# Taking arithmetic off GpSimd in a two-layer attention and expert kernel, and moving dense steps ahead of the final sums

### Which function is being tuned?

```python
x = x + _L0_xattn_ref(_layernorm(x), ctx, ctx, Wh, wg_w, wo_w, gamma, beta)   # attention of the first layer
x = x + _L0_ffn_ref(_layernorm(x), w_gate, w1, w3, w2)     # 8 experts, 2 chosen a token
x = x + _L1_xattn_ref(_layernorm(x), ctx, ctx)             # the second attention
x = x + _L1_ffn_ref(_layernorm(x), ...)                    # 64 experts, 6 chosen, a shared one

# _L1_xattn_ref(q, k, v), S = 128 tokens, width 256
scaled = jnp.einsum('bsd,bse->bde', q, k) * scale
attn = jax.nn.softmax(scaled, axis=1)
out = jnp.einsum('bde,bse->bsd', attn, v)

# _L1_ffn_ref: x [2048, 256]
y_s, g_s = jnp.split(x_flat @ w_shared_up, 2, axis=-1)
shared = silu(g_s) * y_s @ w_shared_down
scores = sigmoid(x_flat @ w_gate)
_, topk_idx = top_k(scores, 6)
w = take_along_axis(scores, topk_idx); w = w / w.sum(-1)
oh = one_hot(flat_e, 64)
pos = cumsum(oh, axis=0)[own expert] - 1     # place of a choice in its expert
valid = pos < 128                            # an expert takes 128 tokens
out = shared + sum over the valid choices of w * (silu(g_r) * v_r) @ w_down[e]
```

### What was edited?

- GpSimd's constants for the last block move ahead of the first gathers; its multiplications there (weights, shared product, `t` half of `code`) go to ScalarE (`q_scale`, `q_codes`) and VectorE (`hs`), and the mask product goes. The 128x6144 `irep1` iota goes: VectorE compares with the constant of the first expert block, in two halves.
- The counting matrix has -CHOSEN on its diagonal, so that a chosen expert's count is marked as such and the product of keys and mask goes.
- The dense up weights are loaded during the first expert block and split (ScalarE high, VectorE low) at its end, before VectorE's first sum for the attention.
- The moments before the second attention are taken in two parts: tiles 0 to 3, then 4 to 15, whose sums and statistics stand among the attention's first tiles. The attention's loops on ScalarE and VectorE are unrolled.
- The plan keeps four dense steps behind the sparse ones instead of three, all ahead of the sums; the last result is added just before the last sum.

```diff
...
+CHOSEN = 1 << 18
...
 HOTS = 2
+HALF = HB * TOP1 // HOTS
 NG = 4
 FIRST = 3
-LAST = 3
+LAST = 4
 
...
+    mo = [Steps(sem(f"moments{i}"), MOMENTS, len(n)) for i, n in enumerate(PARTS)]
+    mo_sd = [Steps(sem(f"moments_sdev{i}"), "sd", len(n)) for i, n in enumerate(PARTS)]
...
-        while done < NB * GD - 1:
+        while done < NB * GD:
             yield from step(done)
             done += 1
         for g in range(NB):
             yield "sum", (1, g)
-        yield from step(done)
+        for g in range(NB - 1):
+            yield "sum", (0, g)
         yield "result", NB - 1
-        for g in range(NB):
-            yield "sum", (0, g)
+        yield "sum", (0, NB - 1)
...
+        after(sp, r_pe)
+        for u in range(2):
+            sp.wait_ge(d_st[u], 16 * (B // 2))
+        sp.dma_start(wup_raw[:].rearrange("p g e k v h -> p (g e) (k v h)"),
+                     wup[0:ND].rearrange("e (p k) n -> p e (k n)", k=KD)).then_inc(got_wd, 16)
...
-        sp.dma_start(wup_raw[:].rearrange("p g e k v h -> p (g e) (k v h)"),
-                     wup[0:ND].rearrange("e (p k) n -> p e (k n)", k=KD)).then_inc(got_wd, 16)
...
-
-        for n in range(W1_PARTS):
-            k, v = n // 2, n % 2
-            pool.wait_ge(w1_hi.sem, w1_hi.at(n, "hi"))
-            pool.tensor_tensor(wup_d[1][:, :, k, v, :, :], wup_raw[:, :, :, k, v, :],
-                               wup_d[0][:, :, k, v, :, :].bitcast(F32), ALU.subtract).then_inc(w1_lo.step("lo"), 1)
-
...
-        pool.iota(ebase[:, :], [[CODE, NS]], base=CODE + 1, channel_multiplier=0,
+        pool.iota(ebase[:, :], [[CODE, NS]], base=CODE, channel_multiplier=0,
...
-        pool.iota(irep1[:, :, :], [[1, P], [0, HB * TOP1]], base=1, channel_multiplier=0,
-                  allow_small_or_imprecise_dtypes=True).then_inc(p_const.step("irep"), 1)
...
-        def w_weigh(h):
-            sig = octet(wt1, h)
-            pool.wait_ge(q_act.sem, q_act.at(0, f"sig{h}"))
-            pool.wait_ge(q_w.sem, q_w.at(h, "rsum"))
-            pool.tensor_tensor(sig, sig, octet(sums[:, 1], h).unsqueeze(2).to_broadcast([P, HB, E1]), ALU.mult
-                               ).then_inc(q_pw.step("w"), 1)
-            pool.wait_ge(q_pw.sem, q_pw.at(h, "w"))
-            pool.wait_ge(q_top.sem, q_top.at(h, "mask"))
-            pool.tensor_tensor(sig, sig, octet(mask1, h), ALU.mult).then_inc(q_pw.step("wt"), 1)
-            pool.wait_ge(q_act.sem, q_act.at(0, f"silu{h}"))
-            shared = octet(lgs, h)[:, :, E1:GS]
-            pool.tensor_tensor(octet(hw, h)[:, :, 0:HS], shared[:, :, HS:2 * HS], shared[:, :, 0:HS], ALU.mult
-                               ).then_inc(q_pw.step("hs"), 1)
-
-        def w_places(h):
...
-            if what == "sums":
-                w_weigh(i)
-            elif what == "codes":
-                w_places(i)
-            elif what == "gather":
...
+            act.wait_ge(mo[i].sem, mo[i].at(n, "var"))
+            act.activation(sdev[:, a:b], mom[:, 4, a:b], ACT.Sqrt, bias=eps[:, e:e + 1], scale=1.0 / D
+                           ).then_inc(mo_sd[i].step("sd"), 1)
...
         after(act, e_dn, *e_wlo)
+        act.wait_ge(got_wd, 16)
+        for n in range(W1_PARTS):
+            k, v = n // 2, n % 2
+            act.activation(wup_d[0][:, :, k, v, :, :], wup_raw[:, :, :, k, v, :], ACT.Copy
+                           ).then_inc(w1_hi.step("hi"), 1)
...
-        after(act, e_ys, f_add)
-        pipeline(act, B, (1, g_scale), (0, g_expo), (0, w1_high), peel=W1_FROM + W1_PARTS + 1)
+        def g_sdev(t):
+            if t == YG - 1:
+                sdev_all(1, 0, 1)
+
+        after(act, e_ys)
+        act.wait_ge(f_add.sem, f_add.at(YG // 2 - 1, "x"))
+        unrolled(B, (0, g_sdev), (1, g_scale), (0, g_expo))
...
+        def q_scale(h):
+            act.wait_ge(q_w.sem, q_w.at(h, "rsum"))
+            for j in range(HB):
+                t = h * HB + j
+                act.activation(wt1[:, t, :], wt1[:, t, :], ACT.Copy, scale=sums[:, 1, t:t + 1]
+                               ).then_inc(q_wt.step(f"w{j}"), 1)
+
         def q_codes(h):
-            act.wait_ge(q_key.sem, q_key.at(h, "hot"))
+            act.wait_ge(q_key.sem, q_key.at(h, "hot1"))
             if h > 0:
                 act.wait_ge(q_tab.sem, q_tab.at(h - 1, "tab"))
+            act.activation(code[:, :, 1, :], hot[:, :, :].rearrange("p e n -> p n e"), ACT.Copy, scale=spare[:, 1:2]
+                           ).then_inc(q_code.step("t"), 1)
             for j in range(HB):
                 n = slice(j * TOP1, (j + 1) * TOP1)
...
+            elif what == "sums":
+                q_scale(i)
...
+        for n in range(W1_PARTS):
+            k, v = n // 2, n % 2
+            dve.wait_ge(w1_hi.sem, w1_hi.at(n, "hi"))
+            dve.tensor_tensor(wup_d[1][:, :, k, v, :, :], wup_raw[:, :, :, k, v, :],
+                              wup_d[0][:, :, k, v, :, :].bitcast(F32), ALU.subtract).then_inc(w1_lo.step("lo"), 1)
+
+        def f_sum(t):
 
             dve.wait_ge(f_two.sem, f_two.at(t, "y"))
-            both_x = x_res[:, bass.ds(2 * t, 2), :]
-            dve.tensor_tensor(both_x, both_x, yin[:, bass.ds(2 * t, 2), 0:D], ALU.add).then_inc(f_add.step("x"), 1)
-
...
+        def f_stats(t):
...
-
-        pipeline(dve, B // 2, (0, f_sum), (1, f_stats))
-        moments(1, f_stat, 0)
...
+                dve.bn_stats(bn[:, 2 * t + v, :], x_res[:, 2 * t + v, :]).then_inc(f_stat.step(f"stats{v}"), 1)
...
+        def f_part(n):
+            a, b = PARTS[1][n]
+            dve.wait_ge(f_stat.sem, f_stat.at(b // 2 - 1, "stats1"))
+            moments(1, n)
+
+        def f_rest(t):
+            if t < YG - 1:
+                for pair in (YG // 2 + 2 * t, YG // 2 + 2 * t + 1):
+                    f_sum(pair)
+                    f_stats(pair)
+            elif t == YG - 1:
+                f_part(1)
+
+        for t in range(YG // 2):
+            f_sum(t)
+        for t in range(YG // 2):
+            f_stats(t)
+        f_part(0)
...
-        pipeline(dve, B, (2, g_rsum), (1, g_max), (1, g_neg), (0, g_norm), (3, g_add), (3, g_stats))
-        moments(2, g_res, 0)
+            dve.bn_stats(bn[:, t, :], x_res[:, t, :]).then_inc(g_res.step("stats"), 1)
...
+        unrolled(B, (2, g_rsum), (1, g_max), (1, g_neg), (0, g_norm), (0, f_rest), (3, g_add), (3, g_stats))
+        after(dve, g_res)
+        moments(2)
...
+            dve.wait_ge(q_act.sem, q_act.at(0, f"silu{h}"))
+            shared = octet(lgs, h)[:, :, E1:GS]
+            dve.tensor_tensor(octet(hw, h)[:, :, 0:HS], shared[:, :, HS:2 * HS], shared[:, :, 0:HS], ALU.mult
+                              ).then_inc(q_w.step("hs"), 1)
...
         def q_valid(h):
-            dve.wait_ge(q_pw.sem, q_pw.at(h, "wt"))
-            dve.scalar_tensor_tensor(out=octet(hw, h)[:, :, HS:HS + ND], in0=pos_p[h][:, :, 0:ND], scalar=float(CAP1),
+            dve.wait_ge(q_pos.sem, q_pos.at(h, "pos"))
+            dve.wait_ge(q_wt.sem, q_wt.at(h, f"w{HB - 1}"))
+            dve.scalar_tensor_tensor(out=octet(hw, h)[:, :, HS:HS + ND], in0=pos_p[h][:, :, 0:ND], scalar=float(CAP1 - CHOSEN),
                                      in1=octet(wt1, h)[:, :, 0:ND], op0=ALU.is_lt, op1=ALU.mult
                                      ).then_inc(q_val.step("valid"), 1)
...
-            dve.tensor_tensor(key1[:, :, :], pos_p[h][:, :, ND:E1], spread_to(ebase[:, :].unsqueeze(1), HB, NS), ALU.add
+                mine(q_key, h - 1, "hot1")
+            dve.tensor_tensor(key1[:, :, :], spread_to(ebase[:, :].unsqueeze(1), HB, NS), pos_p[h][:, :, ND:E1], ALU.subtract
                               ).then_inc(q_key.step("key"), 1)
             mine(q_key, h, "key")
-            dve.tensor_tensor(key1[:, :, :], key1[:, :, :], octet(mask1, h)[:, :, ND:E1], ALU.mult
-                              ).then_inc(q_key.step("keym"), 1)
-            mine(q_key, h, "keym")
...
-                mine(q_pt, h - 1, "t")
-            dve.tensor_tensor(hot[:, :, :], spread_to(whole1[:, :].unsqueeze(1), NS, pairs), irep1[:, 0:NS, :], ALU.is_equal
-                              ).then_inc(q_key.step("hot"), 1)
+            first = CHOSEN // CODE + 1
+            for v, name in enumerate(("hot0", "hot1")):
+                half = slice(v * HALF, (v + 1) * HALF)
+                dve.tensor_tensor(hot[:, :, half], spread_to(whole1[:, half].unsqueeze(1), NS, HALF),
+                                  irep[:, first:first + NS, 0:HALF], ALU.is_equal).then_inc(q_key.step(name), 1)
...
-                    dve.wait_ge(q_pw.sem, q_pw.at(1, "hs"))
-            n = HB * TOP1 // HOTS
-            pairs = slice(j * n, (j + 1) * n)
-            dve.tensor_tensor(hotp1[:, :, pairs], spread_to(place1[:, h, pairs].unsqueeze(1), P, n), irep1[:, :, pairs],
+                    mine(q_w, 1, "hs")
+            pairs = slice(j * HALF, (j + 1) * HALF)
+            dve.tensor_tensor(hotp1[:, :, pairs], spread_to(place1[:, h, pairs].unsqueeze(1), P, HALF), irep[:, :, 0:HALF],
```

(129 more changed lines are left out.)

33 lines of the change are left out of this document (9 added, 24 removed).

### Where does the old version spend its time?

The page is one execution under the profiler, slowest core; times in us unless marked ns, Lnnn a source line. Parts: engine busy times, 40 slices in busy tenths (PEclk is TensorE's granted clock), DMA queues, the critical chain, the costliest instruction groups (busy, mean ns, idle before and its releaser), DMA issues.

```text
span 707.3 us, 11079 instructions
## 1 busy us (share of the span) xinstructions
PE 559.8 (79%) x2895; PEld 456.9 (65%) x2896; DVE 434.6 (61%) x957; ACT 279.9 (40%) x598; POOL 265.9 (38%) x223
## 2 busy tenths in 40 slices
PE   4898777369999999999940768493599999998972
PEld 3787366347888888888830546472478788776751
DVE  2455688746777777777718487799733234334344
ACT  3343355127565666656500566173411222122100
POOL 1113000023444534444326030408326278888630
PEclk9999899559999999999985699698679999999995
DMA  8100597801111111112119900120315166565567
GB/s 259 54 0 0 190 374 254 277 15 38 40 58 44 50 52 47 53 44 56 33 68 353 292 1 1 44 76 15 81 51 159 45 118 125 117 124 118 86 153 238
DMA packets 57168, 74.32 MB, mean 105 GB/s; under 512 B 8621, under 2 KB 42223, under 8 KB 57136
## 3 DMA queue, kind: packets, MB, share of 16 engines
q1 hardware_dynamic: 45168, 52.42, 23.0%
q0 software_dynamic: 11424, 21.12, 13.7%
q10 hardware_dynamic: 544, 0.39, 0.2%
HBM read 52.83 MB, written 21.99 MB: 106 GB/s over the span
## 4 chain that ended last, share of the span: by engine, by line
PE 62%; DVE 13%; issue 8%; DMA 6%; POOL 4%; ACT 4%; DVEq 1%; SPq 1%; ACTq 0%; POOLq 0%
PE bank L1904 10%; PE bank L155 8%; PE bank L157 8%; PE bank L156 8%; PE bank L2019 5%; PE bank L1926 3%; PE bank L1895 2%; DMA rows<-in_ctx 2%; PE bank L1761 2%; PE bank L2054 2%; PE bank L1756 1%; PE bank L2015 1%; DMA fin<-acc_rows 1%; PE bank L2037 1%; POOL xg L901 1%
## 5 line engine op out<-in xcount | busy, mean ns | idle before, releaser
L1474 DVE TENSOR_TENSOR wsp_w_lo<-W,wsp_w_hi 128x1024 fp32r<-128x1024 f32 x78 | 95.5, 1225 | 47.6 <-ACT wsp_w_hi L1046 38.9
L823 POOL DMA_INDIRECT xg<-xn_rows,stage_g x39 | 41.4, 1062 | 130.3 <-issue 86.7
L1046 ACT ACTIVATE wsp_w_hi<-W 128x1024 fp32r x78 | 78.7, 1068 | 3.9 <-DVE rt_wsel L1382 3.9
L911 POOL DMA_INDIRECT acc_rows<-ys,idx x40 | 64.4, 1610 | 36.0 <-DVE ys L1685 21.8
L155 PE MATMUL bank<-wsp_w_hi,xTc_hi 128*128 128x512 f32 x156 | 72.8, 467 | 2.7 <-DVE xTc_lo L1462 2.7
L1904 PE MATMUL bank<-W,hTc 128*128 x312 | 73.8, 379 | 1.3 <-DVE ys L1455 1.3
L1904 PEld LDWEIGHTS bank<-W,hTc 128*128 128x128 f32 x312 | 58.9, 189 | 11.0 <-issue 1.9
L157 PE MATMUL bank<-wsp_w_hi,xTc_lo 128*128 128x512 f32 x156 | 62.4, 400 | 0.0
L156 PE MATMUL bank<-wsp_w_lo,xTc_hi 128*128 128x512 f32 x156 | 61.8, 396 | 0.0
L828 POOL DMA_INDIRECT y_rows<-ys,stage_s x39 | 50.1, 1285 | 25.5 <-DVE ys L1455 15.1
L2019 PE MATMUL bank<-wdn,hTd 128*128 128x256 f32 x192 | 48.8, 399 | 6.6 <-DVE hTd L1659 6.6
(11 more groups left out here) (276 smaller groups left out, 1297.4 us busy)
## 6 DMA issues: line engine op xcount, KB each, us to landing
W<-in_L_ffn_w SPq DMA_DIRECT2D x24, 512.0 KB, 10.0
wrep<-wt_rows SPq DMA_DIRECT2D x96, 64.0 KB, 2.3
acc_rows<-zeros SPq DMA_DIRECT2D x2, 2176.0 KB, 11.3
yin<-y_rows SPq DMA_DIRECT2D x4, 1024.0 KB, 9.0
fin<-acc_rows SPq DMA_DIRECT2D x8, 512.0 KB, 6.5
xn_rows<-rows SPq DMA_DIRECT2D x16, 128.0 KB, 4.2
wdn<-in_L_ffn_w_down SPq DMA_DIRECT2D x1, 2048.0 KB, 17.4
x_rows<-xn SPq DMA_DIRECT2D x16, 128.0 KB, 1.7
```

The source lines that it names most:

```text
L823: pool.indirect_dma_start(xg[:, u, :], None, xn_rows, bass.IndirectOffsetOnAxis(stage_g[:, u, :].bitcast(U32), 0)).then_inc(e_xg[u], 16)
L911: pool.indirect_dma_start(acc_rows[a], bass.IndirectOffsetOnAxis(idx1[:, i:i + 1].bitcast(U32), 0), ys1[:, i % 4, :], None, compute_op=ALU ...
L1046: act.activation(wsp[n][0][:, u, :], part, ACT.Copy).then_inc(e_whi[n].step("hi"), 1)
L1474: dve.tensor_tensor(wsp[n][1][:, u, :], part, wsp[n][0][:, u, :].bitcast(F32), ALU.subtract).then_inc(e_wlo[n].step("lo"), 1)
```

### What were the times without the change?

| | before |
|---|---|
| time, median of 3 (lowest to highest) | 707.53 us (706.3 to 708.85) |
| profiled execution: its own time / span | 709.02 / 707.3 us |
| mean granted TensorE clock (1.0 is 2.4 GHz) | 0.904 |
| PE busy | 559.8 us, 79% |
| PE weight loads | 456.9 us, 65% |
| VectorE (DVE) busy | 434.6 us, 61% |
| ScalarE (ACT) busy | 279.9 us, 40% |
| GpSimd (POOL) busy | 265.9 us, 38% |

### Did it help?

The edit saved 1.4% of the run time.

| | before | after |
|---|---|---|
| time, median (lowest to highest) | 707.77 us (706.3 to 708.85) | 698.13 us (696.17 to 700.03) |
| ratio to before, 95% interval | | 0.9863 (0.9831 to 0.9895) |
| profiled execution: its own time / span | 709.02 / 707.3 us | 699.41 / 697.7 us |
| mean granted TensorE clock | 0.904 | 0.909 |

A forecast was written before the change was run, and what follows sets the result against it. The bound changes by stage: a serial path from expert block to second attention, then VectorE pacing the attention. 707.5 - 10 (upstream) - 8 (end) - 1 (four steps back) = 688.5 us, 8 in 10 between 677 and 699.

The forecast's parts named there:

- The choice: Choice of experts: faster hotp gives 4 us, but ScalarE takes `t`, 5 to 6 us a half; counted as 2 us lost.
- The hotp term: In the choice: hotp, 4.79 us for 3072 columns, falls to 2.6 at hot's pace; two on the path give 4 us.
- The strongest way to the slower side: ScalarE's codes delay tables and kept transposes 8 us each, first attention tiles and sparse chain gain nothing: 711 us; slower 0.04.
- The early start of the attention: Second attention: first matmul moves from 391.32 to about 380 us; twelve tiles' sums compete for VectorE, so 5 of 11 us count.
- The weight split out of the attention: Second attention: tiles come every 3.67 us with the split, 2.54 later; four tiles give 4.5 us, and the load hides it.
- The normalisation: After the second attention: without its GpSimd neighbour xn falls from 0.75 to about 0.41 us a tile, worth 2.5 of 6.02 us.
- The end: Kernel's end: last dense step, waiting for the loaded accumulator, leaves the path, and 2 of the DVEq wait may go: 8 us.
- the fourth step: Kernel's end: keeping four dense steps back may let the sparse chain end a little sooner, 1 us.

### Why was the prediction right in direction and twice too large?

The kernel went from 707.77 to 698.13 us (ratio 0.9863, 0.9831 to 0.9895), and a second timing gave 0.9817; forecast were 688.5 us, with 677 to 699 as the range. The main cause of the gain is that VectorE no longer stands still behind GpSimd, whose instructions held it four times for 1.3 us in the attention and once for 5.6 us in the normalisation: by the second mask of the last block the changed kernel is 14.4 us ahead. The main cause of its small size is that the 128x1920 product `t`, 5.07 us a half, went to ScalarE, for which everything between choice and experts waits: 8.5 of the 14.4 us are gone at the first sparse gather. With `t` alone put back on GpSimd the kernel took 685.6 us, ratio 0.9677 (0.9643 to 0.9712), 9 to 13 us less than the changed kernel; the rest of the change is thus worth 3.2%, 22.7 us, more than the 19 us that were forecast for the whole.

- **The choice, forecast as 2 us lost: the step that failed.** It set 4 us won by two faster hotp (VectorE's comparison of places for the table) against 5 to 6 us of `t` on ScalarE, once. The size of `t` was right (5.07 us), but ScalarE's queue is waited for twice: the scaled weights (3.8 us), `t` (5.0) and the other half of `code` (5.5) stand one behind the other ahead of the first table and of the kept transposes, and `t` and `code` again in the second half: from the end of the first table to the next transposes it took 11.2 us where it took 6.2 before. The hotp term rested on a mean of 4.79 us, which is of 8.08, 1.74, 1.76 and 7.57: two were held by GpSimd's `t` and fell to 1.75, and two had that pace already. Of the two that were held only the first was waited for, by the transposes of the kept weights, and the 6.3 us off it gave nothing, for the same transposes then waited for ScalarE. From the second mask to the first gather it took 52.4 us before and 60.9 after, 8.5 us more; about 2.5 of them are TensorE's clock, for a kernel that is the same up to there took 58.4. With `t` back on GpSimd it took 50.3, at the low clock. The strongest way to the slower side named this very wait, at 8 us a half; it came, at 5, and did not outweigh the rest. No run took the scaled weights off ScalarE.
- **The early start of the attention, forecast 5 us: nothing in the time, 2.7 us in the traces.** With all moments in one part again the kernel took 698.4 us (0.9865, 0.9849 to 0.9882), the same time as the changed kernel's first, with its second mask 2.7 us later behind the last scatter of the first expert block and a higher clock behind that. The first matmul was forecast at 380 us and came at 384.16, 5.9 us sooner than in one part; VectorE paces the attention, and the sums of twelve tiles only move into it. A second cost was not seen: beside GpSimd's additions four of the six small moments took 1.0 to 1.2 us each where they take 0.17 to 0.19 alone, 4.7 us for the six instead of 0.9.
- **The weight split out of the attention, forecast 4.5 us: right in size.** From first to last key matmul the attention took 45.4 us before (391.32 to 436.70) and, started in one part without the split, 40.8 (388.21 to 429.01): 4.6 us. The trace before shows the mechanism, four times:

```profile
405.70 1.79 POOL L848 TENSOR_TENSOR wup_d_lo<-wup_raw,wup_d_hi 128x768 fp32r<-128x768 f32 x1 [20.99 <-ACT wup_d_hi L1061]
406.10 1.41 DVE L1512 TENSOR_SCALAR smx<-smx 128x2 f32<-128x2 f32 x1
```

VectorE's operation on two numbers a row ends with GpSimd's low part and takes 1.41 us, in later tiles 0.11. No run moved the split alone, and the loops were unrolled with it: the later tiles, which had no split beside them, come every 2.43 us instead of 2.54. In the gap the split did hide behind the load: it was done at 367.2 us, and VectorE's first sum started at 373.59.
- **The normalisation, forecast 2.5 us: 6.4 in the traces.** From the last addition to the first transpose it took 9.4 us before and 3.0 after. It was read as a neighbour that slows each xn by half; in fact two xn took 6.33 us while the 5.89 us iota ran, the first of them 6.01, and later ones the usual 0.4. With the iota alone put back 5.4 us of it returned in the trace, and in the time (700.93 us, ratio 0.9906, 0.9886 to 0.9925) 2.8 or 6.0 us, by which of the changed kernel's two timings it is held against.
- **The end, forecast 8 us and 1 for the fourth step: 2.5 us in the time, 4 to 5 in the traces.** The new end alone in the kernel before gave 705.51 us (0.9964, 0.9939 to 0.9989); from the first gather to the end of the span its trace is 5.0 us shorter, those of the changed kernel 3.7 and 4.2. The mechanism was right, the last dense step no longer waits for a load. The term forgot what ran in that wait: four of eight sums, of 1.22 us each, that now stand behind the last dense step. Three steps kept back instead of four changed nothing that the times show (0.9812 against 0.9863 and 0.9817 for the changed kernel); in the traces the fourth is worth 1.1 to 1.6 us, as forecast.

By the traces, counted from the last scatter of the first expert block: 7.7 us (gap and attention) + 6.4 (normalisation) + 0.2 (gates and masks, and rounding) - 8.5 (choice to gather) + 3.7 (gather to end) = 9.5 us. Forecast were 9.5 + 2.5 - 2 + 9 = 19. So gap and attention are short by 1.8, the choice by 6.5 and the end by 5.3, and the normalisation gave 3.9 more. That the total lies inside the range is in part luck: the normalisation's surplus of 3.9 us, whose mechanism was read wrong, made up for more than half of what the choice lost, and without it the time would have been near 702 us (an estimate, 698.1 + 3.9), outside the range.

The Trainium skill, "SBUF — State Buffer", section "Who interferes with whom", states that VectorE's fast two-port modes and GpSimd exclude each other for the whole instruction ("the other fully blocks"), and that an operation with two SBUF inputs is held up by a GpSimd instruction that reads SBUF, not by one that only writes. The traces agree on the second: the iota, which only writes, let two operations of two SBUF inputs pass at 0.18 us, while GpSimd's additions, which read, held such operations for 1.01 and 1.23 us, and its `t`, which reads, held hotp to its own end. They fit the first: the iota held the mean (one input) for 5.61 us, to its end; in which mode the mean ran no row shows.

The Trainium skill, "Perfetto Trace Analysis", section "Optimizing Scalar/DVE Operations", says that work moved between GpSimd and VectorE may not help because they share a port, and that ScalarE is where VectorE's work may go. Here the move of `t` to ScalarE did remove the stall (the hotp beside it fell from 7.57 to 1.75 us), and still cost 9 to 13 us, for ScalarE was the engine that the next stage waited for.

### What carries over to other kernels?

An operation that stalls another engine costs only what that engine's waiters lose: before it is moved, look which engine's last instruction releases the next stage, and do not put the work into that engine's queue. When a mean duration in a group of rows is about twice the usual one, look at the single instructions: one that stood still and fifteen normal ones call for another remedy than sixteen slow ones; the same mistake was made twice here, with xn and with hotp. Before a difference of two or three microseconds is read from two times, find a mark ahead of the change in both traces and count from it: here 3 us of scatter lay ahead of it and 2.5 in the clock behind it. When a step is taken out of a wait, count what used to run in that wait; it comes out with it.

### What did the runs show of the hardware?

- A GpSimd iota of 5.89 us held a VectorE operation on 16 numbers a row until its end (5.61 us instead of 0.18). A GpSimd product of 9.6 us held a 1.75 us comparison to 5.74 and 7.57 us. The hold goes both ways: where the product started first (487.92 us, before) it took 8.13 us, and where a comparison had started 0.18 us ahead of it (467.66 us, with `t` back) 9.57. ScalarE's pieces of `code` took the same beside it and without it (782 and 780 ns). Those pieces read every 48th bf16 of a row: 0.78 us for 240 columns and 5.07 us for the 1920 of `t`, so 2.55 ns for each further column, while a silu of 512 columns that lie together took 598 ns.
- The clock was not the same in executions that had run alike up to there. In the stretch of the second counting matmuls, whose work is the same, the changed kernel's profile has a granted clock of 0.70 (a mean of the two levels, 1.2 and 2.4 GHz), and that of the kernel with three dense steps kept back, the same up to there, has 1.00; the eight 512-column matmuls took 3.58 us in the first and 1.89 in the second, and from the second mask to the first gather it was 60.9 against 58.4 us, a difference that no edit explains. The second profile of the changed kernel and that with `t` back have the low clock there (3.54 and 3.47 us), those with the iota and with the moments in one part the full one. Before it TensorE had been busy 2.54 of 5 us in both. The changed kernel and the one with three steps back, core totals by stretch (stretch, length; PE, PEld, DVE, ACT and POOL busy; clock; DMA share; GB/s):

```profile
460.00:465.00 5.00, 2.54 (x15) 1.40 (x15) 4.74 (x11) 3.51 (x7) 0.00 (x0) 0.96 0.00 0
465.00:470.00 5.00, 5.00 (x21) 2.66 (x20) 4.82 (x20) 0.00 (x0) 0.00 (x0) 0.70 0.00 0
```

```profile
460.00:465.00 5.00, 2.54 (x16) 1.37 (x16) 4.72 (x13) 3.29 (x7) 0.00 (x0) 1.00 0.00 0
465.00:470.00 5.00, 4.84 (x25) 3.18 (x23) 4.83 (x19) 1.50 (x6) 0.00 (x0) 1.00 0.00 0
```

- GpSimd's pace of the sparse chain is steady: behind the first dozen gathers, which are issued ahead, a gather and a scatter-add follow each other every 3.2 us in most of the chain (585.53 to 588.72 us after; the median is 3.18 or 3.19 us in all eight profiles). The chain from first to last scatter-add took 124.5 and 125.1 us with three dense steps kept back and 122.2 to 123.8 in the six kernels and executions with four.
